# Last feed-forward stage of a two-layer decoder: down products turned from rows of features to rows of tokens

## The diff under test

The down products swap their operands: a tile of 128 tokens of the activations is stationary, and 512 columns of the down weights move, so that a PSUM bank holds 128 tokens by 512 features. There are 7 such tiles in a block, 3 early and 4 late, over four banks. VectorE adds them straight to `x`. `acc`, its clearing and `add_back` are gone; in the last block the fourth gate and up unit stands ahead of the early tiles; the last block's tiles 0 to 3 are stored together, and then each of the last three by itself. The activations' high and low parts get two slots, one for each parity of block.

```diff
-def experts(nc, g, norm, name, w_dram, E, acc, weights, shares_dram=None):
+def experts(nc, g, norm, name, w_dram, E, x, a_hi, weights, out):
     U = NH * NC
-    DT = NH * KC
+    early_tiles, late_tiles = range(0, HT // P), range(HT // P, NT)
...
-        PR0, AC0, D0, SH0 = NC, KC, DT, 2 * U
+        PR0, AC0, D0 = NC, NT, NT
+        STORES = ((0, late_tiles[0]),) + tuple((k, k + 1) for k in late_tiles)
+
+        def half(t):
+            return slice(t * HT, (t + 1) * HT)
...
+            rows = out.rearrange("b s d -> (b s) d")
+            for at, to in STORES:
+                sp.wait_ge(acc_done, NT * (E - 1) + to + AC0)
+                sp.dma_start(rows[at * P:to * P].rearrange("(k p) d -> p k d", p=P), x[:, at:to, :]).then_inc(stored, 16)
+            sp.wait_ge(stored, 16 * len(STORES))
...
-                            act.wait_ge(d_done, DT * e + D0)
+                            act.wait_ge(d_done, NT * e + D0)
...
-            def add(e, t):
-                for f in range(KC):
-                    n = DT * e + KC * t + f
-                    dve.wait_ge(d_done, n + 1 + D0)
-                    dst = acc[:, f, t * HT:(t + 1) * HT]
-                    dve.tensor_tensor(dst, ps_d[f][:, 0:HT], dst, ALU.add).then_inc(acc_done, 1)
-
-            def unit(e, n):
+            def add(e, tiles):
+                for k in tiles:
+                    dve.wait_ge(d_done, NT * e + k + 1 + D0)
+                    dve.tensor_tensor(x[:, k, :], ps_d[k % 4][:, :], x[:, k, :], ALU.add).then_inc(acc_done, 1)
+
+            def unit(e, slot, n):
                 t, c = divmod(n, NC)
                 dve.wait_ge(silu_done, U * e + n + 1)
                 dve.tensor_tensor(prod[:, c, :], ps_u[c][:, 0:HT], silu[:, c, :], ALU.mult).then_inc(prod_done, 1)
                 dve.wait_ge(ah_done, U * e + n + 1)
-                dve.tensor_tensor(a_lo[:, t, c, :], prod[:, c, :], a_hi[:, t, c, :].bitcast(F32),
+                dve.tensor_tensor(a_lo[:, slot, c, half(t)], prod[:, c, :], a_hi[:, slot, c, half(t)].bitcast(F32),
                                   ALU.subtract).then_inc(al_done, 1)
 
             def body(e, slot, first, last):
-                unit(e, 0)
+                unit(e, slot, 0)
                 if not first:
-                    add(e - 1, 1)
-                unit(e, 1)
-                unit(e, 2)
-                add(e, 0)
-                unit(e, 3)
+                    add(e - 1, late_tiles)
+                unit(e, slot, 1)
+                unit(e, slot, 2)
+                if last:
+                    unit(e, slot, 3)
+                add(e, early_tiles)
+                if not last:
+                    unit(e, slot, 3)
 
             dve.sem_inc(prod_done, PR0)
             dve.sem_inc(acc_done, AC0)
             norm.vector(dve)
-            dve.memset(acc[:, :, :], 0.0).then_inc(zero, 1)
-            dve.wait_ge(zero, 1)
             each_expert(dve, body)
-            add(E - 1, 1)
+            add(E - 1, late_tiles)
...
+            def bank_free(e, k):
+                n = NT * e + k
+                if k > 3:
+                    return n - 4 + 1 + AC0
+                return n - (NT if k == 3 else 3) + 1 + AC0
+
+            def down(e, slot, tiles):
+                for k in tiles:
+                    pe.wait_ge(acc_done, bank_free(e, k))
                     for c in range(NC):
-                        at = slice(2 * KC * EI + c * D + f * P, 2 * KC * EI + c * D + (f + 1) * P)
-                        y = mm3(pe, ps_d[f][:, 0:HT], w_hi[:, slot, at], w_lo[:, slot, at], a_hi[:, t, c, :],
-                                a_lo[:, t, c, :], c == 0, c == NC - 1)
+                        at = slice(2 * KC * EI + c * D, 2 * KC * EI + (c + 1) * D)
+                        y = mm3(pe, ps_d[k % 4][:, :], a_hi[:, slot, c, tile(k)], a_lo[:, slot, c, tile(k)],
+                                w_hi[:, slot, at], w_lo[:, slot, at], c == 0, c == NC - 1)
                     y.then_inc(d_done, 1)
 
             def body(e, slot, first, last):
...
                     norm.transposes(pe, norm.front, NT)
                     pe.wait_ge(norm.early_lo, NP_)
                 if not first:
-                    down(e - 1, 1 - slot, 1)
+                    pe.wait_ge(al_done, U * e)
+                    down(e - 1, 1 - slot, late_tiles)
                 gate_up(e, slot, 1)
                 if first:
                     pe.wait_ge(norm.lo_done, NT)
                 gate_up(e, slot, 2)
-                down(e, slot, 0)
-                gate_up(e, slot, 3)
+                if last:
+                    gate_up(e, slot, 3)
+                pe.wait_ge(al_done, U * e + NC)
+                down(e, slot, early_tiles)
+                if not last:
+                    gate_up(e, slot, 3)
 
             norm.transposes(pe, 0, norm.front)
             pe.sem_inc(d_done, D0)
             each_expert(pe, body)
-            down(E - 1, (E - 1) % 2, 1)
-
-
-def add_back(nc, g, name, x, acc, out):
-
-    with semaphores(nc, name) as sem, nc.Block() as block:
-        t_done, x_done, stored = map(sem, ("t", "x", "stored"))
-
-        @block.tensor
-        def _(pe):
-            for b in range(NT):
-                if b >= 4:
-                    pe.wait_ge(x_done, b - 3)
-                for k in range(KC):
-                    t = pe.transpose(g.bank[b % 4][:, tile(k)], acc[:, k, tile(b)], g.const("ident"))
-                t.then_inc(t_done, 1)
-
-        @block.vector
-        def _(dve):
-            for b in range(NT):
-                dve.wait_ge(t_done, b + 1)
-                dve.tensor_tensor(x[:, b, :], g.bank[b % 4][:, :], x[:, b, :], ALU.add).then_inc(x_done, 1)
-
-        @block.sync
-        def _(sp):
-            rows = out.rearrange("b s d -> (b s) d")
-            for at, to in ((0, 4), (4, NT)):
-                sp.wait_ge(x_done, to)
-                sp.dma_start(rows[at * P:to * P].rearrange("(k p) d -> p k d", p=P), x[:, at:to, :]).then_inc(stored, 16)
-            sp.wait_ge(stored, 32)
+            pe.wait_ge(al_done, U * E)
+            down(E - 1, (E - 1) % 2, late_tiles)
...
-            acc = st.enter_context(nc.sbuf_tensor("z_acc", [P, KC, T], F32))
+            a_hi = st.enter_context(nc.sbuf_tensor("z_a_hi", [P, 2, NC, T], F32R))
             assert (nc.sbuf_base + 31) // 32 * 32 == z_hT_at
             with transposed(nc, g, "z", z_norm.lead_parts), ExitStack() as w:
                 weights = expert_weights(w, "z", z_raw)
                 z_norm.begin(w, first_expert(a["z_w"], weights))
-                experts(nc, g, z_norm, "z_exp", a["z_w"], FFN // EI, acc, weights)
-            add_back(nc, g, "z_add", x, acc, out)
+                experts(nc, g, z_norm, "z_exp", a["z_w"], FFN // EI, x, a_hi, weights, out)
```

More of the change, by code:

```diff
@@ L2611, in experts @@
         prod = sb("prod", [P, NC, HT])
-        a_hi = sb("a_hi", [P, NH, NC, HT], F32R)
-        a_lo = sb("a_lo", [P, NH, NC, HT], F32R)
-        share = sb("share", [P, 2, T]) if shares_dram is not None else None
+        a_lo = sb("a_lo", [P, 2, NC, T], F32R)
         ps_g, ps_u, ps_d = g.bank[0:2], g.bank[2:4], g.bank[4:8]
-        (raw_in, hi_done, lo_done, gu_done, silu_done, prod_done, sh_done, ah_done, al_done, d_done, acc_done,
-         zero) = map(sem, ("raw_in", "hi", "lo", "gu", "silu", "prod", "sh", "ah", "al", "d", "acc", "zero"))
-        share_in = [sem("share_in0"), sem("share_in1")]
+        (raw_in, hi_done, lo_done, gu_done, silu_done, prod_done, ah_done, al_done, d_done, acc_done,
+         stored) = map(sem, ("raw_in", "hi", "lo", "gu", "silu", "prod", "ah", "al", "d", "acc", "stored"))
         block = ctx.enter_context(nc.Block())
         assert nc.sbuf_base <= GATE_AT - 4 * EW
-        PR0, AC0, D0, SH0 = NC, KC, DT, 2 * U
+        PR0, AC0, D0 = NC, NT, NT
+        STORES = ((0, late_tiles[0]),) + tuple((k, k + 1) for k in late_tiles)
+        def half(t):
+            return slice(t * HT, (t + 1) * HT)
         def each_expert(eng, body):
@@ L2659, in body @@
             def body(e, slot, first, last):
[L2660 to L2668, removed]
+                if not last:
+                    for n in range(NP_):
                         split_low(e + 1, 1 - slot, n)
-            if share is not None:
-                pool.sem_inc(sh_done, SH0)
             norm.gpsimd(pool)
@@ L2688, in body @@
                     act.activation(silu[:, c, :], ps_g[c][:, 0:HT], ACT.Silu).then_inc(silu_done, 1)
[L2689 to L2693, removed]
+                    act.wait_ge(prod_done, U * e + n + 1 + PR0)
+                    act.activation(a_hi[:, slot, c, half(t)], prod[:, c, :], ACT.Copy).then_inc(ah_done, 1)
                     if n < NP_ and not last:
                         if n == 0:
-                            act.wait_ge(d_done, DT * e + D0)
+                            act.wait_ge(d_done, NT * e + D0)
                         split_high(e + 1, 1 - slot, n)
```

## What the kernel has to compute

```python
gate = jnp.einsum('bsd,hd->bsh', x, w_gate)
up = jnp.einsum('bsd,hd->bsh', x, w_up)
gated = _silu(gate) * up
ffn = jnp.einsum('bsh,dh->bsd', gated, w_down)
...
x = x + ffn(layernorm(x))
```

## Where the time went without the edit

| | |
|---|---|
| median of 3 | 2320.65 us |
| span of the profiled execution | 2320.2 us |
| TensorE matmul busy | 2142.7 us (92%) |
| VectorE busy | 1318.1 us (57%) |
| start of the changed stage's first product | 2061.47 us |
| its down matmuls, 128x448 | 384, busy 143.2 us |
| `acc` adds, 128x448 | 64, mean 620 ns |
| clearing of `acc` | 1, 3.0 us |
| transposes in `add_back` | 28, busy 3.3 us |

### Profiler output for the unedited kernel

How to read it: one execution, slowest core, us unless ns; L and a number is a source line. 1 busy time by engine, 2 the same in 40 slices (tenths; PEclk the granted TensorE clock), 3 DMA queues, 4 the chain that set the end, 5 groups by cost and what they waited for, 6 DMA issues and landing times. The chain is left out here.

```text
span 2320.2 us, 40623 instructions
## 1 busy us (share of the span) xinstructions
PE 2142.7 (92%) x14955; PEld 1557.8 (67%) x14955; DVE 1318.1 (57%) x2409; ACT 928.0 (40%) x1673; POOL 990.8 (43%) x858
## 2 busy tenths in 40 slices
PE   7989999788999998889999999588989999989998
PEld 7668877577888887543333333277767777769997
DVE  4754677738787878443333333587853666653333
ACT  2432232345454544246666665125542333232220
POOL 2524555546655664226666665265532110012220
PEclk9999999899999999999999999799999999999999
DMA  3011000221111210567666879530021001011110
GB/s 130 34 60 53 34 28 11 69 68 60 55 61 54 64 50 19 201 220 178 137 144 157 239 197 297 170 97 15 2 78 45 28 28 42 1 34 49 54 54 32
DMA packets 56928, 194.41 MB, mean 84 GB/s; under 512 B 8244, under 2 KB 8500, under 8 KB 49844
## 3 DMA queue, kind: packets, MB, share of 16 engines
q1 hardware_dynamic: 36676, 147.45, 18.4%
q0 software_dynamic: 17280, 38.94, 8.7%
q10 hardware_dynamic: 2784, 5.51, 0.7%
HBM read 158.71 MB, written 33.16 MB: 83 GB/s over the span
## 5 line engine op out<-in xcount | busy, mean ns | idle before, releaser
L2445 PE MATMUL bank<-m_ring,m_bT 128*64 x576 | 262.6, 598 | 0.8 <-DMA m_ring<-in_m_w 0.7
L2447 PE MATMUL bank<-m_upper,m_bT 128*64 128x512 f32 x576 | 262.6, 598 | 0.0
L2368 DVE SCALAR_TENSOR_TENSOR m_prod<-bank,m_slot_rows,m_silu 64x256 f32<-64x256 f32 x144 | 69.6, 483 | 264.5 <-ACT m_silu L2119 261.9
L2445 PEld LDWEIGHTS bank<-m_ring,m_bT 128*64 128x64 f32 x576 | 72.9, 136 | 136.3 <-issue 136.3
L2091 POOL DMA_INDIRECT m_sum<-m_yb,m_idx x72 | 102.8, 1428 | 140.4 <-DVE m_yb L2379 111.1
L1083 ACT ACTIVATE y_att_p_rows<-bank,y_att_n_top 112x375 f32<-112x375 f32 x128 | 71.7, 573 | 183.0 <-DVE y_att_n_top L1129 183.0
L2171 ACT ACTIVATE m_upper<-m_ring 128x1024 f32 x144 | 143.5, 1047 | 3.2 <-issue 3.1
L2473 PE MATMUL bank<-m_ring,m_aT 128*64 x288 | 136.7, 597 | 1.2 <-DVE m_aT L2385 1.2
L2475 PE MATMUL bank<-m_upper,m_aT 128*64 128x512 f32 x288 | 136.7, 597 | 0.0
L333 PE MATMUL bank<-f_lead_hi,f_w_hi 128*128 128x448 f32 x288 | 111.4, 387 | 13.8 <-POOL f_w_lo L1601 4.3
L2656 POOL TENSOR_TENSOR z_w_lo<-z_raw,z_w_hi 128x1024 fp32r<-128x1024 f32 x21 | 50.4, 2398 | 154.7 <-ACT z_w_hi L2682 154.7
(11 more groups left out here) (488 smaller groups left out, 6194.1 us busy)
## 6 DMA issues: line engine op xcount, KB each, us to landing
m_ring<-in_m_w SPq DMA_DIRECT2D x32, 1536.0 KB, 7.9
f_lead_raw<-in_f_wq SPq DMA_DIRECT2D x64, 256.0 KB, 2.6
z_raw<-in_z_w SPq DMA_DIRECT2D x7, 1536.0 KB, 6.6
f_att_wo_raw<-in_f_wo SPq DMA_DIRECT2D x16, 512.0 KB, 4.3
m_sum<-m_slot_rows SPq DMA_DIRECT2D x4, 2048.0 KB, 17.8
x_c_raw<-in_ctxT SPq DMA_DIRECT2D x8, 752.0 KB, 10.4
y_c_raw<-in_ctxT SPq DMA_DIRECT2D x8, 752.0 KB, 10.0
a_raw<-in_a_wqk SPq DMA_DIRECT2D x8, 256.0 KB, 2.8
```

Source lines behind the costliest of these rows:

```text
L2445: pe.matmul(ps_gu[u % 2][0:HP, :], bT[:, n % 2, k, 0:HP], ring[:, bass.ds(slot + at, D)], start=(k == 0), stop=(k == KC - 1))
L2447: o = pe.matmul(ps_gu[u % 2][HP:P, :], bT[:, n % 2, k, HP:P], upper[:, n % 2, at:at + D], start=(k == 0), stop=(k == KC - 1))
```

## On the chip

The edit saved 0.79% of the run time.

Seven executions of the changed kernel gave a median of 2303.16 us (2296.08 to 2318.60), beside 2326.15 us (2314.97 to 2334.31) for seven of the kernel before: a ratio of 0.9921 with a 95% interval of 0.9899 to 0.9944. That is 18 us less, 13 to 23 us by the interval; the ratio rests on all the executions, and the two medians by themselves lie 23 us apart. A second timing of the same two kernels, six and eleven executions, gave 2305.17 and 2322.63 us, ratio 0.9927 (0.9901 to 0.9953). The kernel is faster, by 0.7 to 0.8%, and the time lies inside the predicted range. The single terms of the sum did not all come out as forecast.

What follows compares the result with a forecast made beforehand. TensorE was taken to set the pace in the last stage, until a serial tail after the last block. Savings of 2.8 + 2.6 + 1.6 + 8.2 = 15.2 us gave 2305.5 us, taken as 2306 us, between 2301.5 and 2310.5.

Steps and rivals of the forecast that it cites:

- The tail: From the last `acc` add to the end: 12.2 us shrink to 4.0 us (one add, a 256 KB store, closing), 8.2 us less.
- The wait in the last block: TensorE's 2.56 us idle for the last unit's low part closes, filled by the early tiles: 2.6 us less.
- The slow pace behind the wait: The last 24 matmuls, 6.73 us after the idle time, return to full pace, about 5.1 us: 1.6 us less.
- The pace of the down products: Per block, 42 matmuls of 512 columns take 9.56 us for 9.91 us: 0.35 us less, 2.8 us over 8 blocks.
- The clearing of the accumulator: Clearing `acc` ran on VectorE beside the matmuls, so nothing was counted for removing it.
- The banks: VectorE's adds of about 0.7 us fit inside a tile's 1.37 us, so four banks should suffice.
- The counter-scenario of 2339 us: A bank or activation wait in every block loses 34 us against 15 won, about 2339 us; chance of slower 0.02.

## Afterwards

### Why the prediction was right

The forecast was 2306 us, 14.7 us less than a median of 2320.65 us, in a range of 2301.5 to 2310.5 us. The time was 2303.16 us, and beside its own runs of before the gain was 18 us (ratio 0.9921), 17.5 us in a second timing (2322.63 to 2305.17 us). The direction and the main cause were right; that the time itself fell inside a range of 9 us owes something to luck, since the errors of the terms partly cancelled and the median of before moved by 5.5 us from three executions to seven. The main cause is the end of the kernel: the accumulator's last add stood 12.2 us ahead of the end, and its successor, an add straight into the residual, stands 4.5 us ahead of it; 7.7 us of the gain. Twelve traces, each of one execution, give the parts: before three times and in three edited executions, after twice and in four edited forms. Point by point:

**The tail: 8.2 us predicted, 7.7 measured.** The estimate took one add of 0.7 us, a store of 256 KB at 2.6 us and 0.7 us of rest. The store took 2.3 us, the rest 1.5 us and the whole 4.5 us (4.1 us in one of the edited forms with the same stores). Two experiments on the kernel after looked into the 7.7 us. With its stores moved into a stage of their own the part from the last add on took 9.05 us: 4.5 us belong to the change of stage and to stores that could not start before it, and 3.2 us, on balance, to the transposes and second adds. With only the stores put back to two pieces it took 6.2 us, so a small last piece is worth 1.7 us; this is another division of the same 7.7 us and does not come on top.

**The wait in the last block: 2.6 us predicted, 2.6 to 2.8 measured.** TensorE waited 2.56 us for the activations' low part of the last unit. With only the order of the last block changed in the kernel before, the wait was gone and the stage 2.6 us shorter than in an execution with the same step and no slow end; with only the order put back in the kernel after, the wait of 2.56 us was there again and the stage 4.4 us longer, slow pace behind the wait included. From start to start, with the slower first step behind it, the wait costs 2.8 us.

**The slow pace behind the wait: 1.6 us predicted, 1.6 where it occurs.** The trace of before showed a granted clock of 0.66 over the five us behind the wait. A second trace of the same kernel showed 1.00 there and lost nothing. In traces with the wait the matmuls slowed in five of six (two of the three of before, both of before with one unit of the last block widened to 512 columns, and after with the old order), so the term belongs in the sum with a weight, not in full. It came from one profile and could not know that. The Trainium skill, "TensorE: Matmul & The Clock Gate", section "What's actually happening", says of a cold start that the number of slow matmuls varies from run to run. This case agrees at the entry to the stage, where the first 13, 14 or 15 matmuls were slow, and shows the like behind a wait of 2.56 us, nine or ten slow steps or none.

**The pace of the down products: 2.8 us predicted, and here the step failed.** It compared a 448-column step of 206.5 ns and a 512-column step of 227.5 ns, both read correctly, but took the first as a property of the width. It was a state of that execution. In another trace of the unchanged kernel the 448-column matmuls stepped 202.7 ns through the whole stage; 48 x 202.7 = 9.73 us against 42 x 227.7 = 9.56 us is 0.17 us a block and 1.3 us in all. In executions with the long step the change gained those 1.3 us and 4.0 ns on each of some 1,150 matmuls, 4.6 us, 5.9 together: not only its own down products but also the gate and up products, which it does not touch, ran faster. The 512-column runs between them are the reason. In the kernel before, with only 24 matmuls of the last block made 512 columns wide, the step was 206.5 ns ahead of them and 202.6 ns behind; in two of the six traces of the changed kernel and its forms the first block still had the long step up to its first 512-column tiles, and lost it there; and of 87 streams that started behind 512-column matmuls none had it. So the term is 1.3 or 5.9 us by the execution, and the forecast's 2.8 lay between by accident.

**The clearing of the accumulator: nothing predicted, 1.0 to 1.4 us measured.** The prediction said that it ran on VectorE beside the matmuls, which had no gap until the last block. It ran there, but the profile of before had TensorE waiting 0.9 us for VectorE's product right behind the clearing, a row that was not followed: the clearing held up VectorE's first product, and with it the bank that TensorE needed. With a clearing of the same size put back into the kernel after, the wait was back (0.94 us) and the stage 1.0 to 1.4 us longer than in four traces without it.

**The banks: no wait predicted, none found.** Adds of 0.69 us against tiles of 1.37 us never held TensorE. The counter-scenario of 2339 us, a bank or activation wait in every block, did not come: the only wait of TensorE in the changed stage is at its entry.

The parts add up. At equal steps and without a slow end: 1.3 + 2.6 + 7.7 and 1.0 to 1.4 are 12.6 to 13.0 us, and two such traces are 12.8 us apart (252.8 and 240.1 us from the stage's first matmul to the end). The trace of after had two more slow matmuls at the entry, 0.3 us; without them the part up to the last add differs by 5.4 us, and the parts as read from starts, 1.3 + 2.8 + 1.3, are 5.4 us. With the long step and the slow end 4.6 + 1.6 us come on top, some 19 us, and those traces are 18.7 and 19.0 us longer. Over the three traces of before the mean is 16.8 us, and the timings say 17 to 18. What lies ahead of the stage did not change; it scatters by several us from one execution to the next (the stage's first matmul came between 2060.0 and 2068.8 us in the twelve traces, in no order of kernels). That scatter widens the intervals of the timings, and so the parts were measured inside the stage.

Open is why a stream of 448-column matmuls that starts behind transposes or a wait takes the long step or the short one, and how often: the stream that fills the stage of before took the long one in three of six traces, which is all that was seen.

### What to carry to other kernels

Count a tail from the last product on, not by its busy instructions: here 12.2 us held only 0.6 us of add, 3.3 us of transposes and, mostly beside them, 4.3 us of second adds, and more than half of what was removed (4.5 of 7.7 us) was the change of stage and the stores behind it. Fill the last chain ahead of the final products with products that are ready, and give the last store little to carry.

A pace, or a clock drop, read from one profile can be a state of that execution. Before a gain is summed over a thousand instructions by a difference of 4 ns, a second trace of the unchanged kernel is worth more than a finer reading of the first. And a wait of the busiest engine that stands in the profile once, here 0.9 us behind the clearing, is to be followed to what caused it before work beside that engine is counted as free.

### What the hardware showed that was not expected

The same stream of 448-column fp32r matmuls, at a granted clock of 1.00 and with no idle time, ran at 206.5 to 206.7 ns a step in some executions (nearly every step 206 or 207 ns) and at 202.7 ns in others (199, 202, 203 and 207 ns mixed). A stream took one of the two where it started and kept it, for up to 1,078 matmuls, until a wait, transposes or matmuls of another width broke it; behind 512-column matmuls it was the short one in 87 of 87 streams. 448 columns at 2.4 GHz are 186.7 ns, so 16 and 20 ns come on top; at 512 columns (213.3 ns) it is 14 ns, at 227.7 ns measured. Each of these matmuls has a weight load of 187 or 188 ns beside it.

The Trainium skill, "TensorE: Matmul & The Clock Gate", section "Back-to-back issue gap", puts the step of an isolated matmul at N/2.4 + 2.5 ns, 189 ns for 448 columns and 216 ns for 512, and says that in a stream with weight loads both operations set it. The measured steps are above the formula by 12 to 18 ns, so here the measurements decide. An estimate by that page's formula alone has the swap of operands gain 2.5 ns on each of the 48 matmuls that it does away with, 0.1 us over the stage, where the measured steps give 1.3 us.

A wait of 2.56 us was followed by nine or ten slow steps in five of six traces (373 ns for 448 columns, 427 for 512; granted clock 0.66 over the 5 us behind the wait in each of the five), and by none in the sixth (clock 1.00).
